# Deformable sampling and attention on one core: the weighted values are added over the taps by TensorE, and the softmax sums are inverted in token layout

**Trace summary.** The page is one execution under the profiler, slowest core; times in us unless marked ns, Lnnn a source line. Parts: engine busy times, 40 slices in busy tenths (PEclk is TensorE's granted clock), DMA queues, the critical chain, the costliest instruction groups (busy, mean ns, idle before and its releaser), DMA issues.

```text
span 1633.8 us, 13638 instructions
## 1 busy us (share of the span) xinstructions
PE 1034.2 (63%) x4636; PEld 436.4 (27%) x4636; DVE 1023.4 (63%) x1348; ACT 430.0 (26%) x699; POOL 1038.7 (64%) x1080
## 2 busy tenths in 40 slices
PE   3877885768539576753447746587547748007787
PEld 1535422543215221121211102343311103004213
DVE  5326668357754688667578736756578845834637
ACT  2333313222023233320122322131222421004551
POOL 7077777777777776777777777775676777740000
PEclk9987876878659577775675767697765767558897
DMA  3113222322222221212112221221111222210000
GB/s 142 65 49 116 58 59 56 116 54 59 58 55 84 85 52 46 56 52 62 53 52 55 55 55 52 57 60 45 47 51 49 55 55 55 60 31 1 0 1 7
DMA packets 69884, 90.55 MB, mean 55 GB/s; under 512 B 46400, under 2 KB 47424, under 8 KB 69568
## 3 DMA queue, kind: packets, MB, share of 16 engines
q0 software_dynamic: 33792, 69.27, 15.8%
q1 hardware_dynamic: 10880, 17.31, 3.1%
q10 hardware_dynamic: 25152, 3.15, 1.2%
HBM read 76.56 MB, written 13.11 MB: 55 GB/s over the span
## 4 chain that ended last, share of the span: by engine, by line
PE 31%; DVE 27%; POOL 21%; issue 15%; ACT 4%; DMA 1%; SPq 0%; ACTq 0%; POOLq 0%; DVEq 0%
POOL arena L358 21%; PE PA L792 4%; DVE arena L1189 4%; DVE arena L1140 3%; PE PA L884 2%; DVE pmax L1245 2%; DVE arena L1187 2%; DVE arena L1166 2%; DVE arena L1169 2%; PE PC L707 2%; PE PA L707 2%; PE PB L905 2%; PE PB L806 2%; PE PD L780 1%; PE PA L734 1%
## 5 line engine op out<-in xcount | busy, mean ns | idle before, releaser
L358 POOL DMA_INDIRECT arena<-neighbourhoods,arena x1056 | 1008.8, 955 | 406.2 <-issue 365.0
L543 ACT ACTIVATE arena<-PC 128x512 f32<-128x512 f32 x256 | 142.6, 595 | 249.8 <-PE PC L937 248.2
L1245 DVE TENSOR_REDUCE pmax<-PA 128x1 f32<-128x512 f32 x256 | 165.6, 687 | 46.8 <-PE PA L884 46.5
L884 PE MATMUL PA<-arena 96*128 96x512 bf16 x256 | 127.2, 518 | 98.5 <-DVE pmax L1245 56.1
L1166 DVE TENSOR_TENSOR arena<-arena,desk 128x2304 f32<-128x2304 f32 x32 | 81.7, 2554 | 156.6 <-issue 124.0
L937 PE MATMUL PC<-arena 99*128 99x512 bf16 x256 | 110.2, 477 | 97.4 <-ACT arena L543 83.5
L670 PE MATMUL PA<-const,arena 128*64 128x128 f32 (+1 forms) x128 | 24.4, 355 | 179.7 <-DVEq L1393 67.0
L1189 DVE TENSOR_REDUCE arena<-arena 128x64 f32<-128x2304 f32 x32 | 128.3, 4008 | 1.1
L1140 DVE TENSOR_TENSOR arena<-PA,arena 128x1024 f32<-128x1024 f32 x48 | 58.8, 1225 | 101.5 <-PE PC L792 86.7
L905 PE MATMUL PB<-arena 128*32 128x512 f32 x512 | 87.6, 770 | 6.9 <-ACT ov L538 5.7
L792 PE MATMUL PA<-arena 32*128 32x512 f32 x192 | 70.6, 819 | 29.8 <-DVE arena L1140 23.4
(11 more groups left out here) (239 smaller groups left out, 1570.1 us busy)
## 6 DMA issues: line engine op xcount, KB each, us to landing
arena<-neighbourhoods,arena POOLq DMA_INDIRECT x1056
neighbourhoods<-arena SPq DMA_DIRECT2D x8, 1280.0 KB
arena<-taps_in SPq DMA_DIRECT2D x1, 2768.0 KB, 11.8
whole_entries<-arena ACTq DMA_DIRECT2D x12, 128.0 KB, 2.3
arena<-whole_entries ACTq DMA_DIRECT2D x24, 64.0 KB, 2.4
const<-consts_in SPq DMA_DIRECT2D x1, 1084.0 KB, 9.4
y_out<-arena SPq DMA_DIRECT2D x4, 256.0 KB, 2.7
arena<-select_in SPq DMA_DIRECT2D x1, 768.0 KB, 13.1
```

Source lines behind the costliest of these rows:

```text
L358: pool.indirect_dma_start(out=nbr[:, h, j, :], out_offset=None, in_=tables[b], in_offset=bass.IndirectOffsetOnAxis(ap=slot[:, h, j:j + 1], ...
L543: act.activation(PT[:, (u * T + m) % RING, :], t_bank[m % 2], ACT.Exp).then_inc(s["probs_ready"], 1)
L884: pe.matmul(s_bank[i % 2], qs[0:KS, q:q + P], ks[0:KS, k:k + 512], start=True, stop=True)\
L1245: V.tensor_reduce(pmax[:, i:i + 1], s_bank[i % 2], AX.X, ALU.max).then_inc(s["max_ready"], 1)
```

**Old kernel.**

| what | value |
|---|---|
| time, median of 3 (lowest, highest) | 1640.61 us (1638.59, 1641.04) |
| the profiled execution: its own time, its span | 1635.63 us, 1633.8 us |
| busy: TensorE, VectorE, ScalarE, GpSimd | 1034.2, 1023.4, 430.0, 1038.7 us |
| first gather, last gather begin | 83.0 us, 1450.5 us |
| gathers: shortest, median, longest | 939, 944, 1941 ns |
| GpSimd waits for L1146 (`fill`) from 600 to 700 us | 9.5 us |
| the same from 1100 to 1200 us, and from 1200 to 1300 us | 20.4 us, 8.1 us |
| VectorE's last wait ahead of L1166, ended at 1453.1 us | 24.8 us |
| mean granted TensorE clock, whole span, 700 to 900 us, 1500 to 1633 us | 0.74, 0.65, 0.85 |

**Computes.**

```python
# x: (4, 32, 32, 64) float32; C = 64, G = 4 groups of HC = 16 channels, K2 = 9 taps; x is group-normalised first (_gn)
qkv = conv2d(x @ w_qkv + b_qkv, w_dw, groups=3 * c) + b_dw          # 3x3 depthwise; q, k, v of 64 channels
mask = sigmoid(conv1x1(pconv(q_img, pconv_mask_w), w_mask, b_mask))
for i in range(G):                                                  # dilation 2i + 1
    off = conv1x1(pconv(q_img, pconv_off_w[i]), w_off[i], b_off[i])
    k_list.append(deform_sample(kv[0, :, i], off, mask, dil, dil * PAD))   # 9 taps, bilinear over 4 corners
    v_list.append(deform_sample(kv[1, :, i], off, mask, dil, dil * PAD))
attn = softmax(einsum('bgnc,bgckn->bgnk', qf, ks_), axis=-1)        # over the 9 taps
out = einsum('bgnk,bgckn->bgnc', attn, vs_)
x = x + (out @ w_proj + b_proj)
...
t = tokens(x)                                                       # 4 x 1024 tokens of 64 channels
scores = einsum('bhnd,bhmd->bhnm', q, k) * scale                    # 4 heads of 16, from _ln_t(t)
t = t + einsum('bhnm,bhmd->bhnd', softmax(scores, -1), v) @ W_proj + b_proj
p, i = top_k(softmax(_ln_t(t) @ router_w + router_b), 2)            # 8 experts of 64 x 64
t = t + sum_k p_k / sum(p) * expert_out[i_k]
```

**Patch.** The strided reduction at the end of `attend` is split. TensorE adds the nine taps: nine float32 matmuls of the identity with the 128 x 256 values of one tap each (four groups of four corners by 16 channels), accumulated in a PSUM bank (`value_sum`), placed at fixed points of its program. VectorE then adds the four corners from PSUM (`finish_sum`) at the start of `attend` of the next tile. The very last tile keeps the old reduction. `keep_row` goes from VectorE to ScalarE. In `mixture` and `route` the softmax sums are turned into token layout (128 tokens x 32), inverted there, widened by a ScalarE copy and transposed back, in place of an inversion of 128 x 1,024 elements; the filler matmuls that follow (`keep_awake`) go from 26 to 7. Left out below: the semaphores' names, chain lengths, and the calls of `finish_sum(b, T)` that end each image and of `keep_row` in the last turn.

```diff
         qdesk = desk[:, 0:C].rearrange("p (g c) -> p g c", g=G)
+        sdesk = desk[:, 256:512].rearrange("p (g k c) -> p g k c", g=G, k=4)
         wdesk = desk[:, C:C + 4 * GK].rearrange("p (j k) -> p j k", k=4)
...
+            def keep_row(c, h):
+                act.wait_ge(s["rows_ready"], c * NH + h + 1)
+                act.activation(qs[KS:KS + 3, h * N:h * N + N], PA[KS:KS + 3, :], ACT.Copy).then_inc(s["row_kept"], 1)
...
                     act.activation(osum[:, 512 * hf:512 * hf + 512], o_bank[hf][:, :], ACT.Copy).then_inc(s["osum_kept"], 1)
+                act.wait_ge(s["sums_inverted"], c + 1)
+                act.activation(rec.rearrange("p (t h r) -> p t h r", t=T, h=NH),
+                               small[:, 16:16 + T * NH].rearrange("p (t h) -> p t h", t=T).unsqueeze(3)
+                               .to_broadcast([P, T, NH, 32]), ACT.Copy).then_inc(s["factors_ready"], 1)
                 layer_norm(c, "x2_ready", "var2_ready", "std2_ready")
...
                 later_stacks(c)
+                keep_row(c, 0)
                 for h in range(NH):
                     unit(c, 2 * h)
+                    if h < NH - 1:
+                        keep_row(c, h + 1)
                     sampling(t + h)
...
+            def value_sum(t, k):
+                if k == 0:
+                    hold(pe, s["weighted"], t + 1, s["pe_mark"])
+                last = pe.matmul(sdesk, cst("ident"), prod.rearrange("p (g j c) -> p g j c", g=G, j=K2)[:, :, k, :],
+                                 start=(k == 0), stop=(k == K2 - 1))
+                if k == K2 - 1:
+                    last.then_inc(s["summed"], 1)
+            def value_sums(t):
+                for k in range(K2):
+                    value_sum(t, k)
+            def first_stage(b, early=None, late=None):
...
+                if early is not None:
+                    value_sums(early)
...
+                if late is not None:
+                    value_sums(late)
...
+                        if i == 2 and n % NW in sums:
+                            value_sums(sums[n % NW])
...
-            def attention(c, apart=True):
+            def attention(c, tb=None, apart=True):
...
+                def sum_beside(t, i):
+                    if tb is not None and 4 <= i < 4 + K2:
+                        value_sum(t, i - 4)
                 for i in range(2 * T):
                     scores(c, 0, i)
+                    sum_beside(tb, i)
...
                                 scores(c, h + 1, i)
+                                if h:
+                                    sum_beside(tb + h, i)
...
+                        if tb is not None and u == UNITS - 2 and m == T - 1:
+                            value_sums(tb + 3)
...
-            def mixture(c):
+            def mixture(c, tb=None):
+                for t in range(T):
+                    last = pe.matmul(PA[:, NH * t:NH * t + NH], osum[:, t * P:t * P + P], cst("sum_of")[:, 0::32],
+                                     start=True, stop=True)
+                last.then_inc(s["sums_turned"], 1)
+                keep_awake(c, 7)
+                hold(pe, s["factors_ready"], c + 1, s["pe_mark"])
                 for hf in range(2):
-                    pe.matmul(PA[:, 512 * hf:512 * hf + 512], cst("sum_of"), osum[:, 512 * hf:512 * hf + 512],
-                              start=True, stop=True).then_inc(s["sums_spread"], 1)
-                keep_awake(c, 26)
+                    for t in range(4 * hf, 4 * hf + 4):
+                        last = pe.transpose(PC[:, t * P:t * P + P], rec[:, t * P:t * P + P], ident)
+                    last.then_inc(s["sums_spread"], 1)
+                if tb is not None:
+                    value_sums(tb + 4)
...
+                    if t == len(expert_banks) - 1 and tb is not None:
+                        value_sums(tb + 5)
...
             first_stage(0)
-            for b in (1, 2):
-                first_stage(b)
-                whole_taps(b)
+            first_stage(1)
+            whole_taps(1, {0: 0, 2: 1})
+            first_stage(2, 2, 3)
+            whole_taps(2, {0: 4, 2: 5})
+            value_sums(6)
             pe.wait_ge(s["sel_ready"], 2)
             pe.sem_inc(s["row_kept"], 1)
+            value_sums(7)
             project(0)
-            first_stage(3)
-            for part in (stacks, attention, mixture):
-                part(0)
-            for part in (project, stacks, attention, mixture):
-                part(1)
-            whole_taps(3)
-            for part in (project, stacks, attention, mixture):
-                part(2)
+            first_stage(3, None, 8)
+            stacks(0)
+            attention(0, 9)
+            mixture(0, 9)
+            value_sums(15)
+            project(1)
+            stacks(1)
+            attention(1, 16)
+            mixture(1, 16)
+            whole_taps(3, {2: 22})
+            value_sums(23)
+            project(2)
+            stacks(2)
+            attention(2, 24)
+            mixture(2, 24)
+            value_sums(30)
             project(3)
...
+            def finish_sum(b, tile):
+                last = (tile - 1) % T
+                dve.wait_ge(s["summed"], b * T + tile)
+                V.tensor_reduce(otok[:, last, :].rearrange("p (g c) -> p g c", g=G),
+                                sdesk.rearrange("p g k c -> p g c k"), AX.X, ALU.add).then_inc(s["steps2"], 1)
+                dve.wait_ge(s["steps2"], (b * T + tile) * (S2 - 1))
...
                 t, h, pair = b * T + tile, tile % 2, b * (T // 2) + tile // 2
-                ch = Chain(dve, s["steps2"], t * S2)
+                if tile:
+                    finish_sum(b, tile)
+                ch = Chain(dve, s["steps2"], t * (S2 - 1))
...
-                ch.link(V.tensor_tensor(pv, vals, wdesk.rearrange("p j k -> p (j k)").unsqueeze(2)
-                                        .to_broadcast([P, 4 * GK, HC]), ALU.mult))
-                ch.link(V.tensor_reduce(
-                    otok[:, tile, :].rearrange("p (g c) -> p g c", g=G),
-                    prod.rearrange("p (g j c) -> p g c j", g=G, c=HC), AX.X, ALU.add))
-                assert ch.n == S2, ("S2", ch.n)
+                V.tensor_tensor(pv, vals, wdesk.rearrange("p j k -> p (j k)").unsqueeze(2)
+                                .to_broadcast([P, 4 * GK, HC]), ALU.mult).then_inc(s["weighted"], 1)
+                dve.wait_ge(s["weighted"], t + 1)
+                assert ch.n == S2 - 2, ("S2", ch.n)
+                if t == TILES - 1:
+                    V.tensor_reduce(
+                        otok[:, tile, :].rearrange("p (g c) -> p g c", g=G),
+                        prod.rearrange("p (g j c) -> p g c j", g=G, c=HC), AX.X, ALU.add).then_inc(s["steps2"], 1)
+                    dve.wait_ge(s["steps2"], TILES * (S2 - 1))
...
-            def keep_row(c, h):
-                dve.wait_ge(s["rows_ready"], c * NH + h + 1)
-                V.tensor_scalar(qs[KS:KS + 3, h * N:h * N + N], PA[KS:KS + 3, :], 1.0, None, ALU.mult)\
-                    .then_inc(s["row_kept"], 1)
             def route(c):
                 ch = Chain(dve, s["steps3c"], c * S3C)
+                dve.wait_ge(s["sums_turned"], c + 1)
+                V.reciprocal(small[:, 16:16 + T * NH], PA[:, 0:T * NH]).then_inc(s["sums_inverted"], 1)
                 for hf in range(2):
                     cols = slice(512 * hf, 512 * hf + 512)
                     dve.wait_ge(s["sums_spread"], c * 2 + hf + 1)
-                    ch.link(V.reciprocal(rec[:, cols], PA[:, cols]))
-                    V.tensor_tensor(attT[:, cols], osum[:, cols], rec[:, cols], ALU.mult).then_inc(s["attT_ready"], 1)
+                    V.tensor_tensor(attT[:, cols], PC[:, cols], osum[:, cols], ALU.mult).then_inc(s["attT_ready"], 1)
...
                 maxima(c, 0)
-                keep_row(c, 0)
                 for h in range(NH):
                     if h < NH - 1:
                         maxima(c, h + 1)
                     attend(b, t + h)
-                    if h < NH - 1:
-                        keep_row(c, h + 1)
```

More of the change, by code:

```diff
@@ L96, in hold @@
     eng.sem_inc(mark, 1)
-S1, S2, SLN, S3B, S3C, S3D = 14, 14, 4, 5, 3, 20
+S1, S2, SLN, S3B, S3C, S3D = 14, 14, 4, 5, 1, 20
 def build(nc, x, consts, taps, select, out):
@@ L274, in build @@
         entries_written1 entry_loaded0
-        entry_loaded1 cleared steps3b steps3c steps3d steps3n""".split()
+        entry_loaded1 cleared weighted summed sums_turned sums_inverted factors_ready steps3b steps3c steps3d steps3n""".split()
         s = {n: sem(n) for n in names}
@@ L641, in tail @@
                 for u in range(UNITS):
+                    if u % 2 == 0:
+                        keep_row(3, u // 2)
                     unit(3, u)
@@ L684, in _ @@
             pe.wait_ge(s["loaded_c"], 16)
-            def first_stage(b):
+            def value_sum(t, k):
[9 more added lines that the diff above has]
+            def first_stage(b, early=None, late=None):
```

(6 more changed lines are left out.)

**Outcome.** Faster: a run takes 0.93% less time than it did.

| | before | after |
|---|---|---|
| time, median (lowest, highest) | 1641.04 us (1638.59, 1642.96) | 1626.39 us (1623.72, 1631.16) |
| ratio, 95% interval | | 0.9907 [0.9887, 0.9926] |
| the profiled execution: its time, its span | 1635.63, 1633.8 us | 1629.12, 1627.0 us |
| busy: TensorE, VectorE, ScalarE, GpSimd | 1034.2, 1023.4, 430.0, 1038.7 us | 1119.7, 870.2, 451.5, 1039.0 us |

The kernel got 15 us faster, where 40 were forecast.

What follows compares the result with a forecast made beforehand. The prediction took the kernel to be bound by GpSimd's gathers up to 1451 us. From 1640.6 us it took 35 us of slot waits and 4 us behind the last gather: 1601 us, between 1591 and 1622.

Steps and rivals of the forecast that it cites:

- GpSimd sets the pace, and only its waits for slots can be won: Up to 1451 us GpSimd's 1,056 gathers bind the kernel; other engines add only 41.2 us of waits for unfilled slots.
- VectorE loses 112 us of reductions and 45 us of row copies and inversions: Over 31 tiles, 4.0 us reductions become 0.4 us, 112 us off VectorE; row copies and long inversions take some 45 more.
- A tap on TensorE costs 0.39 us, 3.5 us a tile: TensorE's 279 new matmuls of 256 float32 columns cost 0.39 us each, 3.5 us a tile, some 108 us in all.
- "Nearly all" of GpSimd's waits in the second and third attention turns: GpSimd's 41.2 us of slot waits, in ten places, come nearly all in those turns, where VectorE falls behind.
- Beside the scores the sums slow the maxima by perhaps 2 us a head, less than a tile saves: Where TensorE's sums run beside the scores, VectorE's maxima slow by perhaps 2 us a head, less than a tile saves.
- So slots are filled about 3 us earlier per tile: Slots fill about 3 us earlier per tile, 15 to 20 us by the longest waits; 35 of 41.2 us go.
- Behind the last gather 3 us from the inversion and 1 us from the row copies: After the last gather, the new inversion gains about 3 us and the row copies 1 us.
- The way to the other side, hand-over waits that make it slower: TensorE and VectorE wait for each other, slots fill 0.5 us a tile or more later: 1655 us; chance of slower 0.04.

**Why the time ended at 1626 us and not at 1601.**

The prediction was right in what binds the kernel, and wrong in how much of VectorE's relief would get through. The main cause of the 15 us gained is the reduction taken from VectorE: with the sums moved to TensorE and nothing else changed, the kernel took 1629.1 us against 1641.6. The main cause of the missing 25 us is TensorE's time for the sums: with one tap of nine summed, and everything else as changed, the kernel took 1609.6 us, 17 us less. Of the other 9 us some 3 lie behind the last gather. The rest is open; the hand-overs of every tile, which that kernel kept, are one candidate.

- **GpSimd sets the pace, and only its waits for slots can be won: held.** In eight kernels the last gather began between 1423 and 1454 us; less GpSimd's wait for slots that is 1409 to 1412 us in all of them.
- **VectorE loses 112 us of reductions and 45 us of row copies and inversions: held.** The reduction of 256 columns was put at 0.4 us and took 0.42; VectorE's busy time fell by 153 us, where 157 were forecast. Most of it became idle time of VectorE, as forecast.
- **A tap on TensorE costs 0.39 us, 3.5 us a tile: too low, and near by luck.** It was taken as half of the 770 ns that the row of a 512-column float32 matmul with 32-column weights shows. That row counts 512 instructions for 256 matmuls of the program: a float32 matmul is two instructions here, with a weight load for each. But these instructions overlap, and their busy time, 87.6 us, is only 0.34 us a matmul. The spreading of the softmax sums, with 128-column weights as in the new matmuls, took 7.8 us for 8 matmuls of 512 columns in the kernel before, which by half is 0.49 us. The new matmuls, 558 instructions for 279, took 0.60 us a tap and 5.4 us a tile in busy time; 0.44 us a tap beside the scores at the full clock, 0.79 us (7.14 / 9) where TensorE came from idling.
- **"Nearly all" of GpSimd's waits in the second and third attention turns: read too widely.** 9.5 of the 41.2 us come in the first (tile 12, at 619 us), 2.3 ahead of tile 8, and 28.5 ahead of tiles 24 to 27. Of these, 20.4 us (at 1115 and 1162 us) come where no scores run and VectorE works with TensorE on the table of the next image.
- **Beside the scores the sums slow the maxima by perhaps 2 us a head, less than a tile saves: about right.** VectorE's waits for the scores went from 46.5 to 84.3 us over 16 heads, 2.4 us a head, with the row copies on ScalarE in it; a tile saves 3.6 us.
- **The step that failed: "So slots are filled about 3 us earlier per tile", by which 35 of 41.2 us of waits would go.** It charged TensorE's time only beside the scores, and took VectorE's relief as gained elsewhere. 8 went in the profiled execution. Where VectorE falls behind, VectorE and TensorE work in turn, and what one gains it largely spends waiting for the other. From the end of tile 20's weighting (993.5 us before, 993.9 us after) to that of tile 25's, VectorE was busy 25 us less and waited 23 us more for TensorE. The slot of tile 27, six tiles on, was then filled 7 us earlier and not 18 (its gathers begin at 1244.4 us in place of 1251.7). At an image's end the sum of 7.14 us stands in series, for a reduction of 4.0 us. With the reduction back on VectorE and all else as changed the kernel took 1636.7 us. So the relief with one tap is worth 27 us (1636.7 to 1609.6), and eight of the nine taps on TensorE take 17 back (1609.6 to 1626.4). Seven tiles hold most of that: with eight taps left out in only the seven between the points at which VectorE had caught up and the slots that GpSimd waits for, the time was 1610.8 us; left out in the other 24, it was 1626.3 us. The second number is the sum of a gain and a loss (5.9 us gained by tile 20, 7.7 us lost from there to tile 25 at a lower clock), so it does not show the 24 to be free.
- **What is left even so.** With one tap of nine, VectorE still waited 79 us for TensorE from tile 20 to tile 25, where it had waited 63 us in the kernel before. Most of the 23 us is thus not the eight taps' own time, but TensorE's other work, the hand-overs and the copies; these were not taken apart.
- **Behind the last gather 3 us from the inversion and 1 us from the row copies: half right.** The inversion gave 3.4 us (11.7 to 8.3 us from the copy of the head outputs to the addition of the projection). The row copies did not give 1 us; the stretch ahead got 3.7 us longer. The copy stands in ScalarE's order behind exponentials, and TensorE, which needs the row before its next scores, idles 2.3 us in place of 1.56 at three of the four heads, some 2 us of the 3.7; with the copies alone back on VectorE that stretch was 2.8 us shorter.
- **The way to the other side, hand-over waits that make it slower:** they exist (VectorE waited 98.7 us for sums, and 55 us with one tap of nine), but with all of them kept and one tap summed the kernel took 1609.6 us, one of the two fastest of all that were run. TensorE's time in them costs 17 us; what they cost by themselves no run shows, as none took them out and left the sums on TensorE.

The clock goes with this. The sum that followed 8 us of idling on TensorE was granted 0.50 and then a mean of 0.63 of the full clock, and the three kernels with all sums on TensorE had a mean of 0.782 to 0.786, against 0.729 and 0.737 in the two without them. The Trainium skill says in "TensorE: Matmul & The Clock Gate", section "What's actually happening", that the throttled clock is the default and that activity releases it. The trace agrees, with 0.782 against 0.737.

Open is how much of a sum's cost comes back through this higher clock, since no run held the clock fixed. The 7.7 us above (257.2 us at 0.75 against 249.5 us at 0.78, with the same 934 matmul instructions) are the only hint of its size.

**What to carry to other kernels.**

Ask of every stretch which engines hand over to each other there, not which has the lower busy share: here, over five tiles in which the two worked in turn, 25 us less work on one engine became 23 us more waiting for the other. Charge the moved work in every stretch that a wait hangs on, not only in the one with the most visible overlap. Price a matmul from a row of the same type and the same size of weights, as busy time divided by the matmuls of the program; neither the mean of one instruction nor a row of another weight size carries over. A small copy moved to an engine with a queue of work ahead of it was paid in waiting, though it became shorter itself (1.02 us in place of 1.23).

**What the runs showed of the hardware that was not expected.**

More work on TensorE went with a higher clock and shorter matmuls elsewhere. With the 279 sums alone added the mean granted clock rose from 0.737 to 0.783, and the mean of the matmuls of the scores fell from 518 to 476 ns; with the whole change it was 0.782 and 474 ns. With the sums of 24 tiles cut to one tap it was 0.749 and 485 ns, with all of them cut 0.747 and 492 ns. The 32-row float32 matmuls of `whole_taps` do not follow this: 819 ns before, 761 ns with the whole change, but 741 ns with all sums cut to one tap.
